# Probabilities times v of the second layer in four column tiles instead of two

**Profile.** How to read it: one execution, slowest core, us unless ns; L and a number is a source line. 1 busy time by engine, 2 the same in 40 slices (tenths; PEclk the granted TensorE clock), 3 DMA queues, 4 the chain that set the end, 5 groups by cost and what they waited for, 6 DMA issues and landing times.

```text
span 847.5 us, 35919 instructions; the slowest of 8 cores (842.5 to 847.5 us)
## 1 busy us (share of the span) xinstructions
PE 835.0 (99%) x13459; PEld 748.1 (88%) x13459; DVE 675.7 (80%) x2433; ACT 632.1 (75%) x1292; POOL 697.5 (82%) x804
## 2 busy tenths in 40 slices
PE   9999999999999999999999999999999999999998
PEld 5568899999999999999989999998999999988866
DVE  5648888888898888888878888898888889877752
ACT  3456777888877787887777888777788887777654
POOL 6467989898888988888888888888888888878841
PEclk9999999999999999999999999999999999999999
DMA  4101111111111111111111111111111111111000
GB/s 114 28 26 34 39 47 41 39 38 41 41 43 49 40 46 38 38 40 41 47 45 43 40 35 41 41 44 49 40 40 40 40 40 34 41 41 32 24 24 16
DMA packets 69762, 34.37 MB, mean 41 GB/s; under 512 B 55830, under 2 KB 69272, under 8 KB 69592
## 3 DMA queue, kind: packets, MB, share of 16 engines
q1 hardware_dynamic: 69592, 32.07, 15.2%
HBM read 6.36 MB, written 4.82 MB: 13 GB/s over the span
## 4 chain that ended last, share of the span: by engine, by line
PE 93%; DMA 1%; issue 1%; DVE 1%; SPq 1%; POOL 1%; ACT 0%; DVEq 0%; POOLq 0%
PE ps L491 21%; PE ps L678 15%; PE ps L611 12%; PE ps L574 9%; PE ps L508 6%; PE ps L511 6%; PE ps L509 6%; PE ps L551 6%; PE ps L642 5%; PE ps L486 4%; PE ps L690 2%; DMA kM<-kT 1%; SPq L392 1%; PE ps L448 1%; PE ps L428 0%
## 5 line engine op out<-in xcount | busy, mean ns | idle before, releaser
L1268 POOL TENSOR_TENSOR shifted<-shifted,negmax 113x392 f32<-113x392 f32 x256 | 211.0, 841 | 39.3 <-DVE negmax L1064 36.5
L835 ACT ACTIVATE probs<-shifted 113x392 f32<-113x392 f32 x256 | 129.2, 523 | 76.3 <-POOL shifted L1268 76.3
L843 ACT ACTIVATE probsT<-ps 98x392 f32<-98x392 f32 x256 | 123.1, 496 | 60.1 <-PE ps L491 59.8
L1053 DVE TENSOR_TENSOR shifted<-ps,table 113x392 f32<-113x392 f32 x256 | 134.6, 556 | 30.0 <-PE ps L574 30.0
L491 PE MATMUL ps<-ident,probs 113*98 113x113 f32 x1024 | 138.2, 262 | 1.3 <-DVE shifted L1053 1.3
L1064 DVE TENSOR_REDUCE negmax<-shifted 113x8 f32<-113x392 f32 x256 | 135.5, 550 | 1.1
L611 PEld LDWEIGHTS ps<-vM,probsT 98*49 98x49 f32 x4096 | 101.8, 125 | 20.0 <-issue 9.4
L491 PEld LDWEIGHTS ps<-ident,probs 113*98 113x98 f32 x1024 | 102.3, 127 | 17.3 <-issue 8.9
L611 PE MATMUL ps<-vM,probsT 98*49 98x18 f32 (+1 forms) x4096 | 112.1, 201 | 1.4 <-ACT probsT L843 1.4
L864 ACT ACTIVATE hid<-ps,bfc 128x392 f32<-128x392 f32 x192 | 104.1, 588 | 2.7 <-PE ps L511 1.3
L1260 POOL TENSOR_TENSOR hid_sq<-hid 128x392 f32<-128x392 f32 x96 | 77.9, 839 | 25.6 <-ACT hid L864 25.4
(11 more groups left out here) (111 smaller groups left out, 1916.2 us busy)
## 6 DMA issues: line engine op xcount, KB each, us to landing
kM<-kT SPq DMA_DIRECT2D x64, 85.8 KB
vM<-vA SPq DMA_DIRECT2D x128, 41.3 KB
vM<-vA SPq DMA_DIRECT2D x128, 38.3 KB
x_in<-in_x SPq DMA_DIRECT2D x32, 147.0 KB
kM<-kT SPq DMA_DIRECT2D x128, 36.8 KB
out_y<-y_out SPq DMA_DIRECT2D x32, 147.0 KB
tab<-in_tab SPq DMA_DIRECT2D x1, 392.0 KB, 4.9
par<-in_par SPq DMA_DIRECT2D x2, 152.5 KB, 5.8
```

What stands on the lines that cost most here:

```text
L835: act.activation(probs[:, buf, :], shifted[0:SP, buf, :], ACT.Exp).then_inc(s_ex[L], 1)
L843: act.activation(probsT[:, unit_buffer(L, u), :, :, :], free(ps[bank_of[f"T{L}{u}"]][0:PT, 0:1], (SP, 4), (64, 2), (1, TOK)), ACT.Copy).th ...
L1053: dve.tensor_tensor(shifted[0:SP, unit_buffer(L, u), :], ps[bank_of[f"sc{L}{u}"]][0:SP, 0:UNIT_COLS], table_of(x, L, u), ALU.add).then_inc ...
L1268: pool.tensor_tensor(s, s, free(negmax[:, buf, 0:1], (1, 8), (0, TOK)), ALU.add).then_inc(s_sh[L], 1)
```

**Starting point.**

| | before |
|---|---|
| time, median of 3 runs | 850.7 us (848.75 to 850.95) |
| span of the profiled execution, slowest core | 847.5 us |
| spans of the eight cores | 842.5 to 847.5 us |
| mean granted TensorE clock of the cores | 0.998 to 1.000 |
| TensorE matmul busy | 835.0 us (99%), 13459 records |
| TensorE weight load busy | 748.1 us (88%) |
| Vector, Scalar, GpSimd busy | 675.7, 632.1, 697.5 us |

**Task.**

```python
attn = jnp.einsum('whnd,whmd->whnm', q, k)
attn = attn + bias[None]
attn = attn.reshape(B, nW, NH, N, N) + mask[None, :, None]
attn = jax.nn.softmax(attn.reshape(B * nW, NH, N, N), axis=-1)
out = jnp.einsum('whnm,whmd->whnd', attn, v).transpose(0, 2, 1, 3).reshape(B * nW, N, C)
out = out @ proj_w + proj_b
```

**Change tried.** In the second layer the 49 queries of a window are cut into 25 and 24, and each part is the stationary operand of a matmul of its own. The four parts of a pair go to output partitions 0, 32, 64 and 96; the moving operand is as before. The reciprocal, the division and the turn of that layer then span 120 partitions in place of 113, and the matrix that turns the result is a permutation that closes the gaps, so that ScalarE reads two windows of 49 columns without a gap. The whole bank of the second layer's output is filled with ones at the start, where it was 32 partitions.

```diff
+QUARTERS = ((0, 0, 25), (32, 25, TOK), (64, 0, 25), (96, 25, TOK))
+SQ = 96 + TOK - 25
...
-            def turn(out, x, first, last):
+            def turn(out, x, first, last, at=0):
                 rows = x.ap[0][1]
-                return pe.matmul(out, x, ident[0:rows, 0:rows], start=first, stop=last, is_transpose=True, skip_group_check=True)
+                return pe.matmul(out, x, ident[0:rows, at:at + rows], start=first, stop=last, is_transpose=True, skip_group_check=True)
...
-                        for h in (0, 1):
-                            mm = pe.matmul(g[HALF[h]:HALF[h] + TOK, col:col + width],
-                                           probsT[:, unit_buffer(L, u), p * heads // 2 + n, h, :],
-                                           vM[L][:, 2 * (first + p) + h, :, i, :], start=True, stop=True, skip_group_check=True)
+                        if L == 0:
+                            for h in (0, 1):
+                                mm = pe.matmul(g[HALF[h]:HALF[h] + TOK, col:col + width],
+                                               probsT[:, unit_buffer(L, u), p * heads // 2 + n, h, :],
+                                               vM[L][:, 2 * (first + p) + h, :, i, :], start=True, stop=True, skip_group_check=True)
+                        else:
+                            for row, lo, hi in QUARTERS:
+                                h = row // 64
+                                mm = pe.matmul(g[row:row + hi - lo, col:col + width],
+                                               probsT[:, unit_buffer(L, u), p * heads // 2 + n, h, lo:hi],
+                                               vM[L][:, 2 * (first + p) + h, :, i, :], start=True, stop=True, skip_group_check=True)
...
-                        mm = turn(ps[bank_of[use]][0:C, p * SP:(p + 1) * SP], o_norm[L][:, p, :], p == 0, p == PAIRS - 1)
+                        mm = turn(ps[bank_of[use]][0:C, p * OROWS[L]:(p + 1) * OROWS[L]], o_norm[L][:, p, :], p == 0, p == PAIRS - 1,
+                                  at=(0, 128)[L])
...
-                    dve.reciprocal(rden[L][:, :], free(g[0:SP, hd:hd + 1], (hd + 1, n))).then_inc(s_rd[L], 1)
+                    rows = OROWS[L]
+                    dve.reciprocal(rden[L][:, :], free(g[0:rows, hd:hd + 1], (hd + 1, n))).then_inc(s_rd[L], 1)
```

More of the change, by code:

```diff
@@ L81, in shape_constants @@
     rr, rc = _regions()
-    k = {"ident": np.eye(128, dtype=np.float32)}
+    k = {"ident": np.zeros((128, 128 + SQ), np.float32)}
+    k["ident"][:, :128] = np.eye(128)
+    tokens = [row + n for row, lo, hi in QUARTERS for n in range(hi - lo)]
+    for column, row in enumerate(tokens + [r for r in range(SQ) if r not in tokens]):
+        k["ident"][row, 128 + column] = 1.0
     other_row, other_col = rr[:, None] != rr, rc[:, None] != rc
@@ L135, in rows_of @@
             return bass.AP(ap.tensor, ap.offset, [[ap.ap[0][0] * step, n]] + [list(x) for x in dims])
-        ident = sb("ident", [128, 128])
+        ident = sb("ident", [128, 128 + SQ])
         NT = UNIT_COLS * NUNIT
@@ L199, in swin_program @@
         probsT = sb("probsT", [PT, NUNIT, 4, 2, TOK])
-        rden = [sb(f"rden{L}", [SP, PAIRS * NH[L]]) for L in (0, 1)]
-        o_norm = [sb(f"o_norm{L}", [SP, PAIRS, C]) for L in (0, 1)]
+        OROWS = (SP, SQ)
+        rden = [sb(f"rden{L}", [OROWS[L], PAIRS * NH[L]]) for L in (0, 1)]
+        o_norm = [sb(f"o_norm{L}", [OROWS[L], PAIRS, C]) for L in (0, 1)]
         oT = [sb(f"oT{L}", [C + 1, ST]) for L in (0, 1)]
@@ L851, in o_out @@
                         act.wait_ge(s_pj[L], x.back().count(1, 1))
-                    act.activation(oT[L][0:C, :].rearrange("p (a h t) -> p a h t", a=PAIRS, h=2),
-                                   free(ps[bank_of[f"oT{L}"]][0:C, 0:1], (SP, PAIRS), (64, 2), (1, TOK)), ACT.Copy).then_inc(s_oe[L], 1)
+                    g = ps[bank_of[f"oT{L}"]][0:C, 0:1]
+                    turned_o = free(g, (SP, PAIRS), (64, 2), (1, TOK)) if L == 0 else free(g, (SQ, PAIRS), (TOK, 2), (1, TOK))
+                    act.activation(oT[L][0:C, :].rearrange("p (a h t) -> p a h t", a=PAIRS, h=2), turned_o, ACT.Copy)\
+                       .then_inc(s_oe[L], 1)
             def gelu(x, L, c):
@@ L989, in rest_of_setup @@
                 dve.wait_ge(s_w, NW)
-                for L in (0, 1):
-                    dve.memset(ps[bank_of[f"o{L}"]][32:64, 0:PAIRS * VCOLS[L]], 1.0).then_inc(s_filler, 1)
+                dve.memset(ps[bank_of["o0"]][32:64, 0:PAIRS * VCOLS[0]], 1.0).then_inc(s_filler, 1)
+                dve.memset(ps[bank_of["o1"]][:, 0:PAIRS * VCOLS[1]], 1.0).then_inc(s_filler, 1)
             def stats(x, n, ahead=False):
@@ L1076, in normalise @@
                         dve.wait_ge(s_ot[L], x.back().count(1, 1))
-                    dve.tensor_tensor(free(o_norm[L][:, 0, 0:1], (hd, n), (1, hd)), free(g[0:SP, 0:1], (hd + 1, n), (1, hd)),
+                    dve.tensor_tensor(free(o_norm[L][:, 0, 0:1], (hd, n), (1, hd)), free(g[0:rows, 0:1], (hd + 1, n), (1, hd)),
                                       free(rden[L][:, 0:1], (1, n), (0, hd)), ALU.mult).then_inc(s_on[L], 1)
```

**Effect.** The kernel now needs 2.6% more time.

The changed kernel took 873.24 us (median) beside 849.73 us for the kernel before on the same chips: a ratio of 1.0264, with a 95% interval of 1.0233 to 1.0294. It is slower, by 23.5 us. One of its four runs, 965.43 us, is a slow one (four cores of one die at a granted clock of 0.82 to 0.84); it counts in this median and not in the ratio, and the other three took 869.86 to 875.20 us.

A forecast was written before the change was run, and what follows sets the result against it. The prediction took TensorE to bound the kernel: 850.7 us plus 77 for the added records and 1 for the turn of the result, less 2 for keep-warm and absorbed waits, about 927 us, 8 in 10 between 865 and 937.

The forecast's parts named there:

- TensorE sets the end: Whole kernel: TensorE's matmuls are busy 99% of the span, so time added to its stream is added to the end.
- The 25.2 ns from record to record: Second layer's product with v: 25.2 ns a record is a floor per instruction pair, so twice the records take twice the time.
- The term of 77 us: Second layer's product with v: 3072 more records at 25.2 ns each, added to the kernel's time.
- The way to the other side: Product with v: tiles load and multiply by themselves, four of 25 halve a block; 38 us less, near 812 us; faster 0.09.
- the 120 rows: Turn of the second layer's result: it reads 120 rows in place of 113, about 1 us in all.
- A milder case: Product with v: half of the load goes with the columns, a new record costs some 19 ns, end near 890 us.
- Nothing but the engines' work was priced: Whole sum: records 77 us, turn of the result 1 us, less 2 us for keep-warm and waits absorbed; no instruction-fetch term.

**Why the prediction was wrong, and the side right.**

The forecast was 927 us; 873.24 us were measured beside 849.73 us before. It had the side, slower, but for a reason that did not hold, so the side was luck, and its size was more than three times what was measured (77 us of it for the records, beside 23.5 us in all).

- *TensorE sets the end, so what is added to its stream is added to the time.* Right. TensorE was busy for 99% of the span before, and its stops and its clock are what the change cost.
- *The 25.2 ns from record to record are a floor for each pair of load and matmul, shared by all tiles, so that twice the records cost twice the time.* This step failed. The two groups that stood at 25.2 and 25.6 ns both loaded 49 columns, so they could not tell a floor from work that grows with the columns. With 25 and 24 columns in four tiles a block of 96 records takes 0.94 us, 9.8 ns a record; before, 48 took 1.21 us. The term of 77 us was thus a saving of about 17 us (two blocks a turn, 0.27 us each, in 32 strips). The runs do not tell apart what the fewer columns give and what the two more tiles give. The Trainium skill, "TensorE: Matmul & The Clock Gate", section "Wait — 56ns, not 53.3ns?", gives about 25 ns as the least distance between matmul starts; the 9.8 ns here disagree, and the measurement decides.
- *The way to the other side: independent tiles would halve the blocks, 0.6 us less each.* Half right: each block is 0.27 us faster. About 0.2 us of this is lost again from the transposing of the result on, so a clean turn (one pass of the loop without a stop) is 24.07 us in place of 24.39. It is not the 120 rows: where only the first three units were quartered, the transposing takes 0.33 us, beside 0.32 before. In a clean turn of the changed kernel TensorE's weight loads stand idle for 0.12 us in front of it and 0.15 us a little behind it, each time until VectorE has written `xqT_low`. By this alone the kernel would be faster by about 10 us (0.32 us for some 30 turns).
- *A milder case, in which part of the pace is the load, near 890 us.* The time lies between the kernel before and this, but not by this way, as no turn is slower for its records.
- *Nothing but the engines' work was priced.* This was the missing term, and it is the main cause: **TensorE runs out of instructions.** The change added 6144 of them, and made the stretch from the first layer's scores to the end of the second of the turn's two blocks of products with v 256 instructions in 1.77 us, as many as one fetch of 16 KB brings. Counted over TensorE's records, on the six cores whose trace has all of them, every stop in the changed line ends at a number 256 k + 443, 1.2 to 1.6 us after a packet of instructions has come. When such a boundary falls far enough into that stretch, TensorE stops for 0.8 to 2.1 us, and behind 7 of the 11 stops on the core that ended last its granted clock falls from 2.4 to 1.2 GHz for a while. With a turn cut to exactly four fetches and the boundary near the end of the second block, there was a stop in each of 29 turns and the kernel took 937.24 us; with the same turn and the boundary 128 instructions away, there was none and it took 844.60 us.

The sum on the core that ended last, 873.4 us beside a span of 847.5 before, +25.9: some 30 turns at -0.32 us are -10; stops in front of the changed line +15.7; the granted clock fell to half for 34.1 us, in seven turns, and these are 16.5 us longer than clean turns with the same stops would be; three waits for VectorE +3. That is 25, beside 25.9 measured. So the stops cost about as much again through the clock as by themselves.

The quarters in the first three units alone, whose block follows sparser work, took 844.34 us, 0.9941 of the kernel before; in the last three alone 864.38 us. The loss is thus not in the quartered matmul by itself but where a fetch boundary falls into the stretch in which instructions follow each other most densely. What stays open is why a fetch begins as late as it does: on the core that ended last, between 100 and 183 us, it began when TensorE had between 96 and 266 instructions left to the boundary, in the two longest stops, at 330 and 359 us, with 2 and 54 left, and nothing in the runs says what sets that, nor what passes in the 1.2 to 1.6 us between the end of a fetch and TensorE's next instruction.

**What to carry to other kernels.**

Price the instructions, not only the work: cutting matmuls finer multiplies them, and where a stretch of a few hundred takes less time than the next packet needs to come (here 1.77 us for 256, beside 2.1 us or more), the engine can stop at fetch boundaries, in some turns and not in others. An "issue" idle that comes back every few turns at a shifting place in the same dense block is the sign; count the engine's instructions modulo 256 before blaming the operation. Two groups at the same pace are no floor as long as they share a size: look for what they have in common first.

**What the runs showed of the hardware.**

- TensorE's instructions come in packets of 16 KB, 256 instructions, and its stops in the quartered blocks end at record numbers 256 k + 443 exactly, 1.0 to 1.6 us after the packet's end, in every run that has such stops, on the cores whose trace has all records. The Trainium skill, "Advanced Engine Details and Errata", section "ISA Cache", gives a line of 16 KB as 256 instructions; the trace agrees.
- Matmuls in four tiles of 32 columns follow each other 9.8 ns apart, each with its weight load. The Trainium skill, "TensorEngine Tiling (Array Packing)", section "Key Properties", says that different tiles load and multiply in parallel; the 0.94 us for 96 records agree.
- A stop of 0.8 to 2.1 us of TensorE, in a kernel that otherwise keeps it busy, is often followed by half clock, but not always: behind 7 of 11 on the core that ended last, and in 19 of 29 turns of the run with a stop in every turn.
- A small VectorE instruction took 4.07 to 4.16 us on the core that ended last, in place of 0.17 to 0.64, in the same three turns on all eight cores of the changed kernel, and in no turn of the kernel before. The timeline of VectorE:

```profile
284.83 0.28 DVE L1026 BATCH_NORM_AGGREGATE mvA<-bnA 98x2 f32<-98x6 f32 x3
285.14 4.07 DVE L1029 TENSOR_SCALAR var_epsA<-mvA 98x4 f32<-98x4 f32 x1
289.13 0.54 DVE L1106 TENSOR_TENSOR x_mid<-x_next,ps 98x384 f32<-98x384 f32 x1
```

What held it wasn't tried; the three waits of TensorE for `y_out` behind it, 3.0 us in all, are its price.
